# Delta-net layer with routed experts on eight cores: routing moved into the loop, 48 expert tiles, weight copies issued in a row

## The chip, the cores and the metric

One Trainium2 chip, eight cores, one launch. Each core takes one batch element of 2048 tokens and all the weights; nothing passes between cores. The metric is the device time in microseconds (us) of the slowest core.

## The reference

```python
# x: (8, 2048, 1024) float32; layer norm without scale, eps 1e-5
x = x + delta_net(layernorm(x))     # 16 heads of 64
x = x + moe(layernorm(x))           # 16 experts, top 2

# delta_net, per head and token t
K = K / max(norm(K), 1e-12);  b = sigmoid(x @ Wbeta + b_beta)
W_t = W_{t-1} + b_t * outer(v_t - W_{t-1} k_t, k_t);   o_t = W_t q_t;   out = O @ Wout

# moe
logits = x @ Wg.T + bg;  top 2, softmax over the two
gate, up = even and odd columns of x @ Wgu[e] + bgu[e]
gated = (clip(up, -7, 7) + 1) * min(gate, 7) * sigmoid(1.702 * min(gate, 7))
out = sum over the two experts of weight * (gated @ Wd[e] + bd[e])
```

## The kernel before

**The loop (lines 615 to 672 for TensorE, 875 to 911 for VectorE, 1155 to 1187 for ScalarE).** The 2048 tokens are 16 tiles of 128, and all of x stays in SBUF as float32 (x_sb). A pass i has eleven steps s, and each engine walks the same steps with its own list written out by hand. Pass i squares and applies the powers that invert the triangular matrix of tile i (square, apply_power, acc_power), runs the state recurrence of tile i-1 (state_read, solve, state_write_and_out, out_proj, residual_x) and projects tile i+1 (h_transpose, beta_proj, token_proj, q_proj, k_transpose, gram). GpSimd copies half of hft for the next tile (line 349) and adds the identity into tt (line 352). All large weights of this part are loaded once at the start, float32 to bf16 on the way, by GpSimd's queue.

**Routing (679 to 702, 918 to 1020, 1191 to 1209).** After the loop, pairs of tiles go through the second layer norm, a transpose, the logits, top 2 and the slot of each token in its expert, by 27 chained VectorE steps (semaphore s_rv). SP stores the normalised rows to h2d in DRAM (line 301), GpSimd scatters token numbers to idl (line 383). Ahead of both, GpSimd has issued five weight loads (366 to 374) and SP four bias loads (294, 295).

**Experts (713 to 749, 1031 to 1059, 1210 to 1229).** Sixteen experts with a fixed capacity of 512 slots (CAP), so 64 tiles of 128. Each expert's gate and up matmuls have 128x128 weights as the stationary operand and 512 tokens moving; the down matmuls have 128 tokens stationary and 512 columns moving, and a row of ones adds the bias bd. Token rows are gathered from h2d (line 406), transposed on TensorE (436) and copied to hfe (1026). Gate and down weights have two buffers, up weights one; the output tile outst has two, stored to oed by SP (line 324). VectorE and ScalarE each keep half of an output tile (1058, 1228).

**Combine (lines 419 to 429 and 1060 to 1067).** For each tile of tokens two gathers from oed, each into one of two buffers, two scaled additions into x_sb on VectorE, and a store of out after every fourth tile.

What sets the order: each engine runs its instructions in program order and waits on semaphores; DMAs issued by GpSimd run in one queue (q0 in the profile, which also casts), those of SP in another (q1), both on the same 16 DMA engines.

Of the kernel before, what the change touches and what calls it, by code (L numbers as in the profile page):

```python
# [15 lines left out]
D = 1024  # L16
# [3 lines left out]
NB = 4  # L20
TPB = 4
NC8 = 8
CAP = 512
SLT = 4
XG = ((0, 1), (1, 2), (2, 4), (4, 8), (8, 16))


def build():
# [13 lines left out]
    wgate_d = din("wgate", [E, 128, NC8, D])  # L42
    wup_d = din("wup", [E, 128, NC8, D])
    wd_d = din("wd", [E, 128, NC8, D])
    bgug_d = din("bgug", [E, 128, NC8])
    bguu_d = din("bguu", [E, 128, NC8])
# [3 lines left out]
    idl_d = nc.dram_tensor("idl", [E * CAP], I32, kind="Internal").ap()  # L50
    oed_d = nc.dram_tensor("oed", [E * CAP, D], BF16, kind="Internal").ap()
    xr = x_d.rearrange("(n p) d -> p n d", p=128)
    outr = out_d.rearrange("(n p) d -> p n d", p=128)

    st = contextlib.ExitStack()
    with st:
# [16 lines left out]
        x_sb = place("x_sb", NT * D, F32)  # L73
        iota_f = place("iota_f", 128, F32)
        iota_p = place("iota_p", 1, F32)
        colscr = place("colscr", 24, F32)
# [3 lines left out]
        ones1 = place("ones1", 128, BF16)  # L80
        bbeta_row = place("bbeta_row", 16, BF16)
        bg_row = place("bg_row", 16, BF16)
        wgt_sb = place("wgt_sb", NC8 * E, BF16)
        cw_sb = place("cw_sb", NT * E, F32)
        mark = top[0]
# [4 lines left out]
        wq_t = place("wq_sb", NC8 * D, BF16).rearrange("p (c f) -> p c f", f=D)  # L90
        wout_t = place("wout_sb", NC8 * D, BF16).rearrange("p (c f) -> p c f", f=D)
        wbeta_t = place("wbeta_sb", NC8 * H, BF16).rearrange("p (c f) -> p c f", f=H)
# [5 lines left out]
        junk = place("junk", D, BF16)  # L98
        hst = [place(f"hst{i}", D, BF16) for i in range(2)]
        hft = [place(f"hft{i}", NC8 * 192, BF16).rearrange("p (c w) -> p c w", w=192) for i in range(2)]  # L100
        kq = [place(f"kq{i}", 2048, BF16).rearrange("p (q r w) -> p q r w", q=8, r=2) for i in range(3)]
        ktok = [[place(f"ktok{i}{g}", 512, BF16) for g in range(2)] for i in range(3)]
        vch = [[place(f"vch{i}{s}", 512, BF16) for s in range(2)] for i in range(3)]
# [111 lines left out]
        s_oe = sem("s_oe")  # L215
        s_wo = sem("s_wo")
        s_res = sem("s_res")
        s_bc = sem("s_bc")
        s_onesU = sem("s_onesU")
        d_pre = sem("d_pre")  # L220
        s_rv = sem("s_rv")
# [1055 lines left out]
```

## Time and profile before

| | us |
|---|---|
| median of 3 runs (lowest, highest) | 1888.8 (1887.99, 1903.34) |
| the profiled execution's own time | 1890.96 |
| its span, core 2, the slowest | 1889.4 |
| spans of the eight cores | 1857.5 to 1889.4 |
| granted clock, die 0 and die 1 | 0.850 and 0.854 |

The page gives busy time as PE 1331.6 us (70% of the span), DVE 852.5, ACT 529.7, POOL 223.0. PE is TensorE's matmuls, PEld its weight loads, DVE VectorE, ACT ScalarE, POOL GpSimd, SP the engine that only issues DMAs. L724 is line 724. In the rows of windows the columns are: the window, its length, then busy time with the number of instructions of PE, PEld, DVE, ACT and POOL, the granted clock of TensorE as a share of the full one, the busy share of the 16 DMA engines and the GB/s written. In rows of groups, out<-in names tiles without their buffer numbers. "idle before" is time in which the engine did nothing just ahead of those instructions, with what ended it.

### The profile page before, as it was taken

The numbers are of one execution on the slowest core, as the hardware profiler recorded it, in microseconds if no ns is written. First come the engines' busy times: TensorE is split into PE (matmuls) and PEld (weight loads), VectorE is DVE, ScalarE is ACT, GpSimd is POOL, SyncE is SP. The second block draws the span as 40 slices with busy tenths as digits, with TensorE's granted clock in tenths as the row PEclk, the third lists the DMA queues.
The fourth block names the chain that finished last, engine by engine and source line by source line (L and its number), as shares of the span: only waits on it lengthen the run. The fifth ranks groups of instructions, "written<-read, shape, count | busy, mean of one in ns | idle before, by whom it ended". The sixth has DMA issues, their size and how long they took to land.

```text
span 1889.4 us, 39908 instructions; the slowest of 8 cores (1857.5 to 1889.4 us)
## 1 busy us (share of the span) xinstructions
PE 1331.6 (70%) x16304; PEld 732.1 (39%) x16304; DVE 852.5 (45%) x1832; ACT 529.7 (28%) x1025; POOL 223.0 (12%) x262
## 2 busy tenths in 40 slices
PE   3788888888888601216778978889888889889300
PEld 1555656665565401213333433334333334334100
DVE  2456565655666313643334433344433344434333
ACT  1445545554554301211112221122221122222000
POOL 1010010001001000221011110111110111110132
PEclk8789999999999755557889988899988999989755
DMA  9700000000000195332867778887778787773254
GB/s 174 185 3 3 3 3 3 3 3 3 3 3 3 19 167 72 34 23 45 154 138 139 140 145 157 155 143 135 147 154 158 151 145 143 142 153 71 64 164 150
DMA packets 46192, 174.86 MB, mean 93 GB/s; under 512 B 18880, under 2 KB 18880, under 8 KB 39360
## 3 DMA queue, kind: packets, MB, share of 16 engines
q0 software_dynamic: 17056, 134.35, 39.6%
q1 hardware_dynamic: 28960, 37.95, 7.8%
q8 instruction: 136, 2.23, 0.5%
q14 instruction: 40, 0.33, 0.1%
HBM read 252.02 MB, written 29.41 MB: 149 GB/s over the span
## 4 chain that ended last, share of the span: by engine, by line
PE 54%; DMA 21%; DVE 12%; ACT 5%; another core or an unknown queue 4%; issue 3%; POOL 1%; DVEq 0%; POOLq 0%; SPq 0%
DMA oed<-outst 13%; PE pb L724 12%; PE pb L726 12%; PE pb L742 8%; PE pb L566 5%; DMA hblk<-oed,dst_i 4%; PE pb L574 3%; DMA wq_sb<-wq 2%; PE pb L609 2%; PE pb L453 2%; PE pb L436 2%; PE pb L475 1%; PE pb L461 1%; DVE x_sb L1065 1%
## 5 line engine op out<-in xcount | busy, mean ns | idle before, releaser
L724 PE MATMUL pb<-hfe,gbuf 128*128 128x512 bf16 x1024 | 389.6, 380 | 0.9 <-DVE hfe L1026 0.9
L726 PE MATMUL pb<-hfe,ubuf 128*128 128x512 bf16 x1024 | 389.5, 380 | 0.0
L742 PE MATMUL pb<-wdbuf,gated 128*128 128x512 bf16 x1024 | 259.5, 411 | 129.8 <-DVE outst L1058 120.2
L742 PEld LDWEIGHTS pb<-wdbuf,gated 128*128 128x128 bf16 x1024 | 102.5, 104 | 265.6 <-issue 176.0
L1058 DVE CAST outst<-pb 128x512 bf16<-128x512 f32 x64 | 44.3, 692 | 336.6 <-DMA oed<-outst 209.5
L1218 ACT ACTIVATE sg<-g 128x512 bf16<-128x512 bf16 x128 | 80.6, 629 | 343.1 <-DVE g L1040 334.1
L1228 ACT ACTIVATE outst<-pb 128x512 bf16<-128x512 f32 x64 | 38.2, 597 | 401.2 <-DMA oed<-outst 216.3
L724 PEld LDWEIGHTS pb<-hfe,gbuf 128*128 128x128 bf16 x1024 | 100.4, 98 | 127.2 <-issue 8.8
L726 PEld LDWEIGHTS pb<-hfe,ubuf 128*128 128x128 bf16 x1024 | 100.4, 98 | 119.5 <-issue 1.1
L808 DVE TENSOR_TENSOR tt<-pb,tt 128x512 bf16<-128x512 f32 x160 | 110.1, 688 | 62.8 <-PE pb L475 62.3
L1091 ACT ACTIVATE mm<-pb 128x512 bf16<-128x512 f32 x160 | 95.3, 596 | 148.6 <-PE pb L453 148.0
L1040 DVE TENSOR_SCALAR g<-pb,bgug 128x512 bf16<-128x512 f32 x128 | 96.2, 751 | 86.3 <-PE pb L724 85.1
L352 POOL TENSOR_TENSOR tt<-mt,idrep 128x512 bf16<-128x512 bf16 x32 | 36.9, 1154 | 527.7 <-DVE mt L862 527.7
L406 POOL DMA_INDIRECT hblk<-h2d,eix_i x64 | 66.8, 1043 | 238.4 <-DMA eix_i<-idl 200.9
L1043 DVE TENSOR_TENSOR g<-g,sg 128x512 bf16<-128x512 bf16 x128 | 54.6, 426 | 89.0 <-ACT sg L1218 86.9
L1049 DVE SCALAR_TENSOR_TENSOR gated<-u,g 128x512 bf16<-128x512 bf16 x128 | 88.7, 693 | 4.5 <-DVE u L1045 0.2
L436 PE MATMUL pb<-id_bf,h_stage 128*128 128x128 bf16 x64 | 8.1, 306 | 116.3 <-DVE h_stage L948 116.3
L566 PE MATMUL pb<-wk_sb,hft 128*128 128x512 bf16 x256 | 80.8, 474 | 8.5 <-DMA wk_sb<-wk 7.9
L1222 ACT ACTIVATE u<-pb,bguu 128x512 bf16<-128x512 f32 x128 | 85.7, 670 | 0.0
L566 PE MATMUL pb<-wv_sb,hft 128*128 128x512 bf16 x256 | 63.8, 394 | 26.0 <-DVE ktok L838 18.7
L453 PE MATMUL pb<-mm,mt 64*64 64x64 bf16 x2560 | 75.5, 197 | 5.7 <-ACT mm L1091 4.8
L1094 ACT ACTIVATE mt<-pb 128x512 bf16<-128x512 f32 x128 | 76.8, 600 | 0.2
(162 smaller groups left out, 1817.9 us busy)
## 6 DMA issues: line engine op xcount, KB each, us to landing
gbuf<-wgate POOLq DMA_DIRECT2D x16, 2048.0 KB, 27.6
wdbuf<-wd POOLq DMA_DIRECT2D x16, 2048.0 KB, 14.1
ubuf<-wup POOLq DMA_DIRECT2D x16, 2048.0 KB, 16.1
oed<-outst SPq DMA_DIRECT2D x64, 256.0 KB, 12.9
out<-x_sb SPq DMA_DIRECT2D x4, 2048.0 KB, 7.5
x_sb<-x SPq DMA_DIRECT2D x1, 4096.0 KB, 33.4
wk_sb<-wk POOLq DMA_DIRECT2D x1, 2048.0 KB, 18.1
wv_sb<-wv POOLq DMA_DIRECT2D x1, 2048.0 KB, 31.3
```

Source lines behind the costliest of these rows:

```text
L453: mm = pe.matmul(psum[BA][HALF[r], js], cur_t[HALF[r], js], cur[HALF[r], js], start=(j == 0), stop=(j == 7))
L566: mm = pe.matmul(psum[bank][:, :], hft[t % 2][:, dc, 64 * g:64 * g + 128], w[:, dc, g * 512:(g + 1) * 512], start=(dc == 0), stop=(dc == N ...
L724: mg = pe.matmul(psum[j % 2][:, :], gbuf_t[sl][:, dc, j * 128:(j + 1) * 128], hfe_t[sl][:, dc, :], start=(dc == 0), stop=(dc == NC8 - 1))
L726: mu = pe.matmul(psum[2 + j % 2][:, :], ubuf_t[:, dc, j * 128:(j + 1) * 128], hfe_t[sl][:, dc, :], start=(dc == 0), stop=(dc == NC8 - 1))
L742: pe.matmul(psum[4 + dh][:, :], gated[:, fc * CAP + s * 128:fc * CAP + s * 128 + 128], wdbuf_t[sl][:, fc, dh * 512:(dh + 1) * 512], start= ...
L808: ve.tensor_tensor(out=acc, in0=psum[BC][:, :], in1=acc, op=ALU.add)._wait_ge(s_Tm, lvl(t, k, sub) + 1).then_inc(s_Te, 1)
L1040: ve.tensor_scalar(out=g1_scr[pj], in0=psum[pj][:, :], scalar1=bgug_col[sl][:, j:j + 1], scalar2=7.0, op0=ALU.add, op1=ALU.min)._wait_ge(s ...
L1049: ve.scalar_tensor_tensor(out=gated[:, j * CAP:(j + 1) * CAP], in0=u1_scr[pj], scalar=1.0, in1=g1_scr[pj], op0=ALU.add, op1=ALU.mult)._wai ...
L1091: ac.activation(out=mm_[sub][k % 2], in_=psum[BA][:, :], func=AF.Copy)._wait_ge(s_sqa, lvl(t, k, sub) + 1).then_inc(s_ea, 1)
L1094: ac.activation(out=mt_[sub][k % 2], in_=psum[BB][:, :], func=AF.Copy)._wait_ge(s_sqb, lvl4(t, k, sub) + 1).then_inc(s_eb, 1)
L1218: ac.activation(out=s_scr[pj], in_=g1_scr[pj], func=AF.Sigmoid, scale=1.702)._wait_ge(s_g1, n + 1).then_inc(s_sg, 1)
L1222: ac.activation(out=u1_scr[pj], in_=psum[2 + pj][:, :], func=AF.Identity, bias=bguu_col[sl][:, j:j + 1])._wait_ge(s_up, n + 1).then_inc(s_ ...
```

## The change

- **Routing** moves into the loop, which becomes passes -1 to 18: tile t is normalised and its logits are made in pass t+2, its top 2, slots and bias in pass t+3. Its PSUM bank is BX, the one that state_read and solve use, so state_read also waits for s_lc and s_bx. bn_stats and bn_aggr replace the sum, the ScalarE square and the variance in both layer norms. The bias bd is added to x in the loop, by one matmul of the token weights with bd for each half (bias_down, add_bias).
- **Memory.** Ten of the sixteen tiles of x (x_lo) are spilled to xsp in DRAM after their bias and come back at the end of the expert stage; their room takes weights.
- **Copies.** In passes 0 to 15 GpSimd issues 16 transfers right after the hft copy: down and up weights of expert i, DRAM to DRAM, float32 to bf16, in pieces of 128 rows of 2 KB written. In passes 13 to 15 it issues direct loads for expert 15 (from the float32 weights) and expert 0.
- **Index work.** From the counts, VectorE works out the expert of each of 48 tiles of 128 tokens and the row numbers of weights and tokens. A tile that has the expert of the one before it in its stream gets indices out of bounds, for which nothing is to move. Tiles past the last token get expert 15.
- **Expert stage.** 48 tiles in three interleaved streams (tiles 0 to 15, 47 down to 32, 16 to 31), each with one set of weight buffers. Gate and up matmuls have 128 tokens moving. Gate weights are gathered from float32 in pieces, up (with the biases behind them) and down from the bf16 copies. Four token blocks, four output tiles.
- **Combine.** 32 buffers, so no gather waits for an addition; every tile is stored by itself.

```diff
-CAP = 512
-SLT = 4
+NSP = 10
+NTL = 48
+REG = 2048
+NPC = 4
+            def precast(e, c):
+                rows, cols = slice(e * 128, (e + 1) * 128), slice(c % NC8 * D, (c % NC8 + 1) * D)
+                if c < NC8:
+                    gp.dma_start(out=wsd_d[rows, cols], in_=wd_d[e, c]).then_inc(d_pc[e // 4], 16)
+                else:
+                    gp.dma_start(out=wsu_d.bitcast(BF16)[rows, cols], in_=wup_d[e, c - NC8]).then_inc(d_pc[e // 4], 16)
...
+            for i in range(-1, NT + 3):
+                f = i + 1
+                if f < NT:
+                    gp.tensor_copy(hft[f % 2][:, :, 128:192], hft[f % 2][:, :, 0:64]
+                                   )._wait_ge(s_hTe, f + 1).then_inc(s_hA, 1)
+                if 0 <= i < NT:
+                    for s in range(8):
+                        precast(i, 2 * s)
+                        precast(i, 2 * s + 1)
+                if f < NT:
+                    for sub in range(2):
+                        gp.tensor_tensor(out=tt_[f % 2][sub], in0=mt_[sub][0], in1=idrep, op=ALU.add
+                                         )._wait_ge(s_Mt, 4 * f + 2 * sub + 2).then_inc(s_T0, 1)
...
+                if i >= 3:
+                    scatter_ids(i - 3)
+                if i == NT - 3:
+                    gp.wait_ge(d_sp, 16 * NSP)
+                    for h in range(2):
+                        load_gate(1, E - 1, h)
+                    load_up(1, E - 1)
+                if i == NT - 2:
+                    gp.wait_ge(s_q, 2 * NT)
+                    for h in range(2):
+                        load_gate(0, 0, h)
+                    load_up(0, 0)
+                    load_dn(0, 0)
+                if i == NT - 1:
+                    gp.wait_ge(s_gr, 4 * NT)
+                    load_dn(1, E - 1)
...
+            def gather_dn(n):
+                st_, _, tile = stream_of(n)
+                gp.indirect_dma_start(
+                    out=dn_w[st_], out_offset=None, in_=wsd_d,
+                    in_offset=IndirectOffsetOnAxis(ap=wdi_i[:, tile:tile + 1], axis=0),
+                    bounds_check=last_row, oob_is_err=False).then_inc(d_dn[st_], 16)
...
+            gp.wait_ge(s_ix, IX_RID)
+            gp.wait_ge(d_ids, 16 * 2 * NT)
+            gp.indirect_dma_start(
+                out=idg[0:NTL, :], out_offset=None, in_=idl_d.rearrange("(a b) c -> a (b c)", b=128),
+                in_offset=IndirectOffsetOnAxis(ap=rid_i[0:NTL, 0:1], axis=0)).then_inc(d_idg, 16)
...
+            for n in range(NTL):
+                if n + 3 < NTL:
+                    gp.wait_ge(s_up, 2 * n + 1)
+                    gather_gate(n + 3, 0)
+                if 1 <= n < NTL - 2:
+                    gp.wait_ge(s_dn, n)
+                    gather_dn(n + 2)
+                if n + 4 < NTL:
+                    gp.wait_ge(s_xp, n + 1)
+                    gather_h(n + 4)
+                if n + 3 < NTL:
+                    gp.wait_ge(s_up, 2 * n + 2)
+                    gp.wait_ge(s_g1, 8 * n + 8)
+                    gp.wait_ge(s_u1, 8 * n + 8)
+                    gather_up(n + 3)
+                    gather_gate(n + 3, 1)
...
+                if sub == 0 and t >= 1:
+                    pe.wait_ge(s_lc, t - 1)
+                    pe.wait_ge(s_bx, max(2 * (t - 2), 0))
...
+                    if 2 <= i <= NT + 1 and s == 7:
+                        r_transpose(i - 2)
+                    if 2 <= i <= NT + 2 and s == 8:
+                        r_logits_prefix(i)
+                    if 3 <= i <= NT + 2 and s in (9, 10):
+                        bias_down(i - 3, s - 9)
...
+                for f in range(4):
                     for dc in range(NC8):
+                        w0 = 4096 * h + 512 * dc + 128 * f
+                        rhs = hxT[n % 2][:, dc * 128:(dc + 1) * 128]
+                        first, last = (f == 0 and dc == 0), (f == 3 and dc == NC8 - 1)
+                        mg = pe.matmul(psum[2 * h][:, f * 128:(f + 1) * 128], gu_w[st_][:, w0:w0 + 128], rhs,
+                                       start=first, stop=last)
+                        mu = pe.matmul(psum[2 * h + 1][:, f * 128:(f + 1) * 128],
+                                       gu_w[st_][:, NC8 * D + w0:NC8 * D + w0 + 128], rhs, start=first, stop=last)
...
+            x_transpose(0)
+            for n in range(NTL):
+                gate_up(n, 0)
+                if n >= 1:
+                    down(n - 1)
+                if n + 1 < NTL:
+                    x_transpose(n + 1)
+                gate_up(n, 1)
+            down(NTL - 1)
...
+                    if 2 <= i <= NT + 1:
+                        if s == 0:
+                            r_stats(i - 2)
+                        elif s == 1:
+                            r_aggr(i - 2)
+                        elif s == 4:
+                            r_norm(i - 2)
+                        elif s == 8:
+                            r_logits(i - 2)
+                    if 3 <= i <= NT + 2:
...
+                        elif s == 8:
+                            top_counts(i - 3)
+                        elif s == 9:
+                            top_place(i - 3)
+                            add_bias(i - 3, 0)
+                        elif s == 10:
+                            add_bias(i - 3, 1)
```

## Rows read from the trace of the kernel before

**Rows 1.** Windows of four stages; columns as in the section on the profile.

```profile
64.00:653.00 589.00, 503.08 (x11847) 350.37 (x11847) 343.05 (x684) 298.50 (x602) 44.03 (x46) 0.94 0.04 12
653.00:870.00 217.00, 35.38 (x576) 30.43 (x576) 89.66 (x438) 27.77 (x81) 42.19 (x51) 0.51 0.57 77
870.00:1768.00 898.00, 767.67 (x3679) 336.54 (x3680) 360.37 (x636) 191.92 (x319) 91.18 (x114) 0.92 0.72 137
1768.00:1889.40 121.40, 0.47 (x2) 0.00 (x0) 41.89 (x33) 0.60 (x1) 36.96 (x32) 0.52 0.44 141
```

**Rows 2.** The same view: one pass of the loop, and its last stretch.

```profile
501.80:538.70 36.90, 31.87 (x755) 22.26 (x753) 22.30 (x46) 19.21 (x41) 2.89 (x4) 0.95 0.01 3
532.00:539.70 7.70, 6.47 (x127) 3.88 (x124) 7.68 (x19) 2.00 (x4) 2.31 (x2) 1.00 0.01 3
```

**Rows 3.** Chain of waits in order of time: start us, us, what.

```profile
521.77 1.89 PE pb L574 x32
...
670.69 61.66 another core or an unknown queue
...
1138.38 17.42 DMA oed<-outst
...
1248.83 3.45 PE pb L742 x16
```

**Rows 4.** DMA queues, 670 to 690 us: packets, MB, share of 16 engines.

```profile
q0 software_dynamic: 232, 3.34, 98.4%
q1 hardware_dynamic: 231, 0.01, 1.4%
```

**Rows 5.** DMA issues, whole span: KB each, median us from issue to landing.

```profile
oed<-outst SPq DMA_DIRECT2D x64, 256.0 KB, 12.9
out<-x_sb SPq DMA_DIRECT2D x4, 2048.0 KB, 7.5
```

**Rows 6.** Waits, from 1768 us on: us in total, times, longest.

```profile
DVE x_sb L1065 <- DMA hblk<-oed,dst_i: 71.4, 24, 6.9
```

**Rows 7.** Groups by form: count, busy us, mean ns, idle before, its releaser.

```profile
L1040 DVE TENSOR_SCALAR g<-pb,bgug 128x512 bf16<-128x512 f32 x128 | 96.2, 751 | 86.3 <-PE pb L724 85.1 <-issue 1.2
L1049 DVE SCALAR_TENSOR_TENSOR gated<-u,g 128x512 bf16<-128x512 bf16 x128 | 88.7, 693 | 4.5 <-DVE u L1045 0.2
L1218 ACT ACTIVATE sg<-g 128x512 bf16<-128x512 bf16 x128 | 80.6, 629 | 343.1 <-DVE g L1040 334.1 <-issue 9.0
L869 DVE TENSOR_TENSOR x_sb<-pb,x_sb 128x512 f32<-128x512 f32 x32 | 22.1, 689 | 14.7 <-PE pb L609 14.7
L928 DVE TENSOR_REDUCE rc<-x_sb 128x1 f32<-128x1024 f32 x16 | 18.7, 1211 | 0.0
L948 DVE TENSOR_SCALAR h_stage<-x_sb,rc 128x1024 bf16<-128x1024 f32 x8 | 7.0, 878 | 62.4 <-DMA h2d<-h_stage 61.8 <-DVE rc L942 0.6
L963 DVE TENSOR_SCALAR cw_sb<-lgt,rc 128x16 f32<-128x16 f32 x16 | 2.9, 226 | 0.0
```

**Rows 8.** Timeline: start us, us, engine, instruction, idle before it.

```profile
654.51 0.54 POOL L369 DMA_DIRECT2D wdbuf<-wd  x1
...
854.89 1.03 POOL L406 DMA_INDIRECT hblk<-h2d,eix_i  x1 [11.68 <-DMA eix_i<-idl]
857.52 0.95 POOL L406 DMA_INDIRECT hblk<-h2d,eix_i  x1 [0.30 <-issue]
858.46 1.01 PE L436 MATMUL pb<-id_bf,hblk 128*128 128x128 bf16 x8 [23.72 <-DMA hblk<-h2d,eix_i]
```

**Rows 9.** DMA queues, 1800 to 1850 us.

```profile
q0 software_dynamic: 1120, 3.67, 25.0%
q1 hardware_dynamic: 912, 3.60, 21.0%
```

**Rows 10.** Windows again: the first weight loads, and a stretch of the combine.

```profile
5.00:45.00 40.00, 15.07 (x57) 5.60 (x57) 7.34 (x15) 6.19 (x13) 2.46 (x5) 0.83 1.03 179
1800.00:1850.00 50.00, 0.00 (x0) 0.00 (x0) 17.98 (x14) 0.00 (x0) 16.91 (x14) 0.50 0.46 146
```

More of the change, by code:

```diff
@@ new lines, in sp_prog @@
+            for n in range(NTL):
+                tile = stream_of(n)[2]
+                sp.wait_ge(s_de[0], n + 1)
+                sp.wait_ge(s_de[1], n + 1)
+                sp.dma_start(out=oed_d[tile * 128:(tile + 1) * 128, :], in_=outst[n % 4]).then_inc(d_oe[n % 4], 16)
+                if n == NTL - 2:
+                    sp.wait_ge(s_dn, NTL - 2)
+                    for t in range(NSP):
+                        sp.dma_start(out=x_back[t], in_=xsp_d[t * 128:(t + 1) * 128, :]).then_inc(d_xb, 16)
@@ L335, in pool_prog @@
+            for j in range(NT):
+                t = (j + NSP) % NT
+                sp.wait_ge(s_y, 2 * j + 2)
+                sp.dma_start(out=out_d[t * 128:(t + 1) * 128, :],
+                             in_=xs(t) if t >= NSP else x_back[t]).then_inc(d_out, 16)
+            sp.wait_ge(d_out, 16 * NT)
         def pool_prog(gp):
@@ new lines, in down @@
+            def down(n):
+                st_, r, _ = stream_of(n)
+                pe.wait_ge(s_gated, 2 * n + 2)
+                pe.wait_ge(d_dn[st_], 16 * (r + 1) if st_ == 2 else 16 * (4 + r))
+                pe.wait_ge(s_de[0], n)
+                pe.wait_ge(s_de[1], n)
+                for fc in range(NC8):
+                    for dh in range(2):
+                        mm = pe.matmul(psum[4 + dh][:, :], gated[n % 2][:, fc * 128:(fc + 1) * 128],
+                                       dn_w[st_][:, fc * D + dh * 512:fc * D + (dh + 1) * 512],
+                                       start=(fc == 0), stop=(fc == NC8 - 1))
+                mm.then_inc(s_dn, 1)
@@ L772, in dve_prog @@
             ve.wait_ge(s_cst, 3)
-            ssum, ssq, mean, vpe, rstd, mrstd = [colscr[:, i:i + 1] for i in range(6)]
             def heads(ap):
@@ new lines, in out_half @@
+            def out_half(n):
+                if n >= 4:
+                    ve.wait_ge(d_oe[n % 4], 16 * (n // 4))
+                ve.tensor_copy(outst[n % 4][:, 0:512], psum[4][:, :])._wait_ge(s_dn, n + 1).then_inc(s_de[0], 1)
+            x_keep(0)
+            for n in range(NTL):
+                gate_half(n, 0)
+                if n >= 1:
+                    out_half(n - 1)
+                if n + 1 < NTL:
+                    x_keep(n + 1)
+                gate_half(n, 1)
+            out_half(NTL - 1)
@@ L1231, in build, with out_half @@
+            def out_half(n):
+                if n >= 4:
+                    ac.wait_ge(d_oe[n % 4], 16 * (n // 4))
+                ac.activation(out=outst[n % 4][:, 512:1024], in_=psum[5][:, :], func=AF.Copy
+                              )._wait_ge(s_dn, n + 1).then_inc(s_de[1], 1)
+            for n in range(NTL):
+                up_half(n, 0)
+                if n >= 1:
+                    out_half(n - 1)
+                up_half(n, 1)
+            out_half(NTL - 1)
         with nc.Block() as blk:
```

1090 lines of the change are left out of this document (558 added, 532 removed).

## The prediction, made before the change was run

> **What bounds the kernel now.** I read the stage windows first. They split the 1889.4 us into five stages: a start of 64 us, the attention loop of 589, a routing stage of 217, the expert stage of 898 and the combine of 121 [rows 1]. The loop and the experts are TensorE's: it is busy 503 of 589 us and 768 of 898. Routing is nobody's: PE 35 us, DVE 90, DMA share 0.57. So each stage is its own question.
>
> Loop: one pass takes 36.9 us with PE busy 31.9, DVE 22.3, ACT 19.2, and DMA almost idle at 0.01. In its last 7.7 us DVE has no gap (7.68 busy), and there PE waits for DVE's results [rows 2].
>
> Routing: the chain of waits holds one piece of 61.7 us. DVE can't overwrite h_stage until its store to h2d has landed, and that store is in SP's queue while five weight loads sit in GpSimd's. In 20 us of it the two queues moved 232 and 231 packets: one against one. The loads' packets carry 14 KB and take 1.36 us (98.4% of 16 x 20 us over 232); the others ahead of the store are tiny bias pieces, 0.01 MB in all [rows 3, 4].
>
> Experts: 64 tiles of 128 slots, 14.0 us each. The chain shows 17 us per expert in "DMA oed<-outst": two staging tiles, and a 256 KB store that takes 12.9 us to land behind the weight loads [rows 3, 5]. Combine: VectorE waits 71 us for gathers, of which only two are ever under way, since there are two buffers [rows 6].
>
> **The change part by part.**
>
> *Routing inside the loop.* The 217 us stage goes; its work is spread over passes 2 to 18. Per pass DVE gains two bn_stats and one aggregate (a sum of 1024 took 1.21 us), the normalisation (0.81 to 0.88), two additions of 128x512 (0.69 each) and some 20 small operations of 0.16 to 0.23 us, about 7.5 us in all; PE gains 8 transposes (0.6), 9 narrow and 3 prefix matmuls (0.7) and 2 of 512 columns (0.4), 1.8 us by the paces below [rows 7]. Most of DVE's share lies in its gaps (36.9 - 22.3 us). Not hidden is what falls into the gapless stretch: four small ones at steps 8 and 9 (0.7 us), placing (0.6), the first addition (0.69), then bias_down(1), which waits for that addition, and the second one, for which the next state_read waits (1.4 with hand-overs). That is 3.4 us, and 0.6 for PE's own work elsewhere: 4.0 a pass. Bounds: 1.8 (PE alone) and 9.3 (all of it). The sum: 13 passes (3 to 15) x 4.0 + 1.5 for pass 2 + 6 for pass 16 = 59.5, then two passes that hold only routing, whose small steps run one after another, 9 us each: the loop ends at 653 + 59.5 + 18 = 731.
>
> *The copies.* 16 passes x 16 transfers, each 512 KB of float32 read and 256 KB of bf16 written, DRAM to DRAM. GpSimd issues one in 0.54 us [rows 8], so 16 in a row cost 9 us at the head of the pass. Behind them on GpSimd stand the two additions into tt (wanted about 30 us later, since mt comes then), the two id scatters and the next pass's hft copy; none is late, so the row itself costs nothing. Cover gone (issuing at over 30 us a row), tt and with it apply_power would be late one for one. On the DMA engines the trace has no such copy. Nearest rows: 0.18 us for a packet of 3.9 KB (3.60 MB in 912 packets, 21.0% of 16 x 50 us) and 0.18 for 3.3 KB [rows 9]. A row reads 4 KB and writes 2 KB: 0.18 us if only the read counts, 0.29 if both do; 128 rows per engine and pass make 24 or 37 us. I take 30, between: reads alone ran at 358 GB/s here (179 written as bf16), on all cores at once [rows 10], and the write is extra. 30 is under 41, so the queue drains in each pass. SP's stores (h2d, spilled x) pass one packet for one, but against packets of 0.2 us, not 1.36: their landing stays far under the two passes that they have.
> For this the Trainium skill has a rule ("HBM Reference", Specifications (TRN2)): two cores share a stack and get about 358 GB/s each. If reads and writes both count, 12.6 MB a pass take 35 us and the experts start 9 us later than below; the start's 358 GB/s of reads agrees with the figure, and no run so far shows reads with writes.
>
> *The queue at the end of the loop.* GpSimd's queue is first in, first out, and the last id scatter (pass 18) stands behind the copies of 13 to 15 and five-sixths of two experts' weights. A 2 MB cast load is 11.7 us at 179 GB/s [rows 10]. Pass 13 starts near 581: copies to 612; last expert's gate and up (issued 621) to 645; copies 14 to 675; expert 0's three to 710; copies 15 to 740; the last expert's down to 752. So the ids are down at 753, not 731; the 26 index operations (6 to 8 us) are hidden in that. Then gather the id rows (4), transpose and combine (1.5), gather and transpose tokens (3.6 from issue to PE [rows 8], and 2): experts start at 765, against 870. Bounds by the copy prices: 750 and 775.
>
> *48 tiles.* A tile is now 128 matmuls of 128 columns, 16 of 512, 8 transposes. 32 of 128 columns with new weights each took 1.89 us in the loop, 59 ns: 7.56 us. 16 of 512: 3.45 [rows 3]. Transposes 0.6 (1.01 for the 8 at the lower clock [rows 8]; half of the array time goes at the full one). Four hand-overs at 0.1: 12.1 us, x 48 = 581. I keep 59 ns since there is no long wait to lower the clock; at the start, after idleness, the clock starts at its lower level, 1.2 of 2.4 GHz (routing's mean is 0.51 of full [rows 1]), 3 us more. DVE per tile: eight tensor_scalar on 128 columns at 0.35 (between 0.23 for 16 and 0.75 for 512), two clips 0.30, two products 0.43, two gated 0.69, x_keep 0.69, output 0.69: 7.0 us, ACT 4.2 [rows 7] (clip, product and copies by the same view). The chain behind a half (1.4 + 0.63 + 0.43 + 0.69 + hand-overs, 3.4) fits under the next half's 3.8. Last tile's chain and down: 7.
> Worked out from the reference's own inputs, each core fills 39 to 42 tiles and changes weights 14 or 15 times after the two preloads and the third stream's first load. A set is one cast load (11.7) and two plain ones of 2 MB (7.5 each, the landing of a 2 MB store [rows 5]): 26.7 us x 16 = 427, plus 48 x 1.65 for tokens and outputs, 506 of 581 us. Each stream is asked again only three tiles (36 us) later, so single changes hide; where two streams change in one round I allow 20 us in all. Stores have four buffers, 48 us, so the 17 us waits go. Experts end at 765 + 581 + 3 + 7 + 20 = 1376.
>
> *Combine.* 32 gathers without a wait on buffers: 32 x 1.27 = 41 us of issuing (0.95 and 0.30 between two [rows 8]), DVE 32 x 1.29 = 41; DMA 16.8 MB at 146/0.46 = 317 GB/s [rows 10] = 53 us, the largest. With 7 us to the first pair, 4 for the last store and 6 for the x rows that come back (5.2 MB, ahead of the last output store in SP's queue): 70. 1446; the profiled run was 1.6 us over its span, and 2 us over the median: 1448.
>
> **Rivals.** (a) *Copies set the pace*: reads, writes and eight cores together make a row of 16 take 45 to 50 us. Then they end near 64 + 16 x 45 + 70 = 854, experts start at 865: 1548. For it: no row has such traffic; against: 358 GB/s of reads. (b) *GpSimd paces the experts*: seven indirect issues a tile at 1.27 us are 9 us of 12 [rows 8]; if rows of 8 and 16 KB cost more to issue, or weights come late, a tile takes 15: +139, 1587. The Trainium skill's "SBUF — State Buffer" (Who interferes with whom) lets VectorE's copies hold back GpSimd's descriptors, which would push the same way. (c) *More is hidden*: passes at +1.8, copies at 24: experts at 735 and no stalls, 1398. (d) *The other side: DRAM to DRAM collapses.* A row of 16 over 67 us (188 GB/s, both directions) puts the expert start past 1206 and the whole past 1889; at 75 us, 64 + 1200 + 70 + 10 = 1344 start, 2027. Against: even the mixed routing stage moved 77 GB/s at share 0.57, which is 135 written. (e) *The skip doesn't skip*: if an index out of bounds still moves its row, 48 sets x 26.7 = 1282 + 79 replace 581: 2228.
>
> **How the numbers follow.** Forecast 0.53, own range 1415 to 1490 (pass +-1.5 us x 14, tile +-0.5 us x 48, tail +-10); (a) 0.18; (b) 0.14; (c) 0.07; (d) 0.04; (e) 0.03; within 1% (about what a measurement tells from no change) 0.01. Faster 0.92, same 0.01, slower 0.07. The range takes (a), (b) and nearly all of (c): 1395 to 1620.
>
> **What would show it.** Right: passes near 41 us; DMA share of 0.7 to 0.8 there with a gap in each pass; "DMA idl" or a GpSimd wait of some 20 us ahead of the experts; 59 ns between matmuls, tiles near 12.1 us, few waits for weights; no "DMA oed<-outst"; combine near 70. Wrong: DMA share at 1.0 all through the loop (a), GpSimd busy over 90% in the experts (b), 48 full sets of bytes (e), or a granted clock of half in the expert stage.

## The result, and the profile after

The changed kernel takes 2002.7 us (median of 4 runs, 1976.4 to 2120.4), the kernel before 1896.1 beside it on the same chip: ratio 1.052, 95% interval 1.038 to 1.065. Slower by 5%, where 1448 us and 0.92 for "faster" had been said. The profiled execution took 1976.4 us, its slowest core (core 3) 1974.8. In some runs the cores of one die are slower at a lower granted clock, here in the one of 2120.4 us; the ratios leave such runs out, and a time given for a kernel is the median of its runs unless the text says otherwise.

The stage windows of the kernel after, core 3: the loop, the wait behind it, the experts, the combine (window, length, busy time and instructions of PE, PEld, DVE, ACT, POOL, then granted clock, DMA share, GB/s written).

```profile
64.00:1100.00 1036.00, 637.33 (x12164) 442.83 (x12165) 429.51 (x1048) 307.54 (x633) 214.67 (x347) 0.74 0.86 89
1125.00:1203.00 78.00, 0.00 (x0) 0.00 (x0) 2.83 (x11) 0.00 (x0) 0.00 (x0) 0.50 0.42 25
1213.00:1911.00 698.00, 586.62 (x7288) 467.29 (x7288) 304.51 (x767) 195.49 (x529) 327.09 (x320) 0.95 0.66 168
1911.00:1974.00 63.00, 0.00 (x0) 0.00 (x0) 41.11 (x32) 0.00 (x0) 35.54 (x32) 0.53 0.87 301
```

Against the stages of [rows 1]: the routing stage is gone, experts and combine are shorter (698 for 898, 63 for 121), and the loop with the wait behind it takes 1150 us from where it took 589. One pass shows how; it is the pass of [rows 2] again, now with routing and copies:

```profile
457.31:522.76 65.45, 42.16 (x775) 28.91 (x775) 28.18 (x71) 19.64 (x41) 13.11 (x21) 0.73 0.88 78
```

65.5 us instead of 36.9; no engine is busy for two thirds of it, the clock is at 0.73 of full, and the DMA share is 0.88, not 1. So neither a queue that never drains nor an engine fills the pass. What TensorE waits for, passes 3 to 13 of core 3 (us in total, times, longest):

```profile
PE pb L571 <- issue: 36.1, 15, 6.1
PE pb L579 <- issue: 30.5, 7, 7.6
PE pb L680 <- POOL hft L441: 29.3, 11, 3.2
PE pb L593 <- issue: 28.4, 6, 8.2
PE pb L687 <- issue: 25.5, 4, 8.8
```

"issue" is time in which the profile shows nothing to wait for. Before, the same stretch had 1.0 us of it in all. It falls into the middle of groups that hold no wait. From the timeline of TensorE (start, length, then in brackets the idle time before), two of these places:

```profile
540.79 0.31 PE L593 MATMUL pb<-tt,mm 64*64 64x64 bf16 x8
546.50 0.37 PE L593 MATMUL pb<-tt,mm 64*64 64x64 bf16 x7 [5.40 <-issue]
...
554.60 0.32 PE L593 MATMUL pb<-tt,mm 64*64 64x64 bf16 x10
558.57 0.28 PE L593 MATMUL pb<-tt,mm 64*64 64x64 bf16 x6 [3.64 <-issue]
```

TensorE stops for 5.4 us after the eighth of sixteen matmuls of one group. Of the DMA queues (packets, MB, share of 16 engines), q8 carries instructions. In 543 to 546 us and in 554 to 557 it has one packet each, and none in 546 to 550:

```profile
q0 software_dynamic: 223, 0.41, 106.2%
q8 instruction: 1, 0.02, 1.9%
```

```profile
q8 instruction: 1, 0.02, 2.8%
```

Put beside each other, the 47 rows of TensorE's timeline from 64 to 1000 us with 2 us or more "<-issue" (222 us in all) and the ends of the q8 packets: 40 of the 47 stops end 0.8 to 2.2 us after such a packet. A moment picked at random between 64 and 1000 us lies that close behind such a packet only 14% of the time. So I take q8 to bring TensorE's instructions, 16 KB a packet through the same DMA engines, and the stops to be times in which TensorE has run out of them. That is read from timing; no run changes the fetch itself.

The wait behind the loop, from GpSimd's timeline: the last id scatter is issued at 1120, the gather of the list 83 us later.

```profile
1120.43 0.97 POOL L434 DMA_INDIRECT idl<-pay,dst_i  x1 [0.50 <-issue]
1203.46 0.90 POOL L505 DMA_INDIRECT idg<-idl,rid_i  x1 [82.07 <-DMA idl<-pay,dst_i]
```

Queue 0 empties only at about 1163, and then for 40 us there is not one packet on core 3, though the scatters haven't landed. That was the first hint that the packets of a scatter of 4-byte pieces don't show its whole price.

### The profile page after: what moved, and what is told of

Read it like the earlier page. It is cut to its first block, busy times and chain, and to the rows that moved or that the text cites. A ratio compares the mean times of both kernels' runs of the same rounds, so it can differ in the third digit from the quotient of the medians.

```text
span 1974.8 us, 46974 instructions; the slowest of 8 cores (1867.8 to 1974.8 us)
## 1 busy us (share of the span) xinstructions
PE 1256.5 (64%) x19698; PEld 928.4 (47%) x19698; DVE 815.0 (41%) x1979; ACT 514.2 (26%) x1185; POOL 599.1 (30%) x740
## 4 chain that ended last, share of the span: by engine, by line
PE 52%; issue 19%; DVE 9%; DMA 8%; another core or an unknown queue 7%; ACT 3%; POOL 1%; POOLq 0%; DVEq 0%; SPq 0%; ACTq 0%
PE pb L871 9%; PE pb L873 8%; PE pb L687 8%; PE pb L886 7%; PE pb L695 5%; DMA sa_gu<-wsu,wdi_i 3%; PE pb L571 3%; DMA wq_sb<-wq 2%; PE pb L593 2%; PE pb L579 2%; DMA sb_gu<-wsu,wdi_i 2%; PE pb L730 1%; PE pb L554 1%; PE pb L649 1%
## 5 line engine op out<-in xcount | busy, mean ns | idle before, releaser
L871 PE MATMUL pb<-hxT,sb_gu 128*128 128x128 bf16 x1024 | 131.8, 227 | 34.6 <-DMA sb_gu<-wsu,wdi_i 23.0
L871 PE MATMUL pb<-hxT,sa_gu 128*128 128x128 bf16 x1024 | 134.8, 229 | 17.6 <-issue 8.6
L873 PE MATMUL pb<-hxT,sa_gu 128*128 128x128 bf16 x1024 | 134.7, 229 | 12.3 <-issue 12.1
L871 PE MATMUL pb<-hxT,sc_gu 128*128 128x128 bf16 x1024 | 127.7, 222 | 18.1 <-issue 15.8
L873 PE MATMUL pb<-hxT,sb_gu 128*128 128x128 bf16 x1024 | 131.4, 227 | 10.5 <-issue 10.3
L873 PE MATMUL pb<-hxT,sc_gu 128*128 128x128 bf16 x1024 | 127.4, 222 | 9.4 <-issue 9.3
L593 PE MATMUL pb<-tt,mm 64*64 64x64 bf16 x2560 | 84.1, 209 | 64.2 <-issue 63.2
L871 PEld LDWEIGHTS pb<-hxT,sb_gu 128*128 128x128 bf16 x1024 | 104.2, 102 | 37.8 <-issue 37.6
L871 PEld LDWEIGHTS pb<-hxT,sa_gu 128*128 128x128 bf16 x1024 | 105.7, 103 | 25.3 <-issue 25.0
L873 PEld LDWEIGHTS pb<-hxT,sa_gu 128*128 128x128 bf16 x1024 | 105.6, 103 | 14.1 <-issue 13.7
L571 PEld LDWEIGHTS pb<-mm,mt 64*64 64x64 bf16 x2560 | 68.0, 123 | 93.5 <-issue 89.5
L871 PEld LDWEIGHTS pb<-hxT,sc_gu 128*128 128x128 bf16 x1024 | 101.5, 100 | 22.2 <-issue 21.8
L873 PEld LDWEIGHTS pb<-hxT,sb_gu 128*128 128x128 bf16 x1024 | 104.2, 102 | 15.7 <-issue 15.5
L695 PE MATMUL pb<-hft,wq_sb 128*128 128x128 bf16 x1024 | 92.9, 272 | 26.2 <-issue 21.0
L873 PEld LDWEIGHTS pb<-hxT,sc_gu 128*128 128x128 bf16 x1024 | 101.6, 99 | 14.3 <-issue 14.0
L593 PEld LDWEIGHTS pb<-tt,mm 64*64 64x64 bf16 x2560 | 68.0, 123 | 70.5 <-issue 70.0
```

The source lines that it names most:

```text
L571: mm = pe.matmul(psum[BA][HALF[r], js], cur_t[HALF[r], js], cur[HALF[r], js], start=(j == 0), stop=(j == 7))
L593: mm = pe.matmul(psum[BC][HALF[r], js], power[HALF[r], js], acc[HALF[r], js], start=(j == 0), stop=(j == 7))
L695: mm = pe.matmul(psum[bank][:, q * 128:(q + 1) * 128], wq_t[:, dc, p * 128:(p + 1) * 128], hft[t % 2][:, dc, 64 * g:64 * g + 128], start=( ...
L871: mg = pe.matmul(psum[2 * h][:, f * 128:(f + 1) * 128], gu_w[st_][:, w0:w0 + 128], rhs, start=first, stop=last)
L873: mu = pe.matmul(psum[2 * h + 1][:, f * 128:(f + 1) * 128], gu_w[st_][:, NC8 * D + w0:NC8 * D + w0 + 128], rhs, start=first, stop=last)
```

## The experiments

In all of them a pass is measured in the same way: the start of GpSimd's hft copy (L441 in the kernel after) in pass 14 less that in pass 3, over 11, and of that the median of the eight cores of the profiled execution. Before: 36.7 us. After: 67.5. In passes 1 and 2, which have copies but no scatters yet, the kernel after takes 53.4. The runs were made on several chips, each beside the kernel before on the same chip, so their ratios compare better than their times.

**e1_direct.** No copies; up and down are gathered from float32.

```diff
-                        precast(i, 2 * s)
-                        precast(i, 2 * s + 1)
...
-                    out=dn_w[st_], out_offset=None, in_=wsd_d,
+                    out=dn_w[st_], out_offset=None, in_=wd_d,
```

> No copies at all: the 256 DRAM-to-DRAM transfers are gone, and the expert stage gathers up and down from float32 as it does gate (up and down as one gather each of 32 KB rows, the biases as one more small gather). Theory F (TensorE's instruction fetches wait behind the copies on the shared DMA engines, so TensorE stops in the middle of groups and its clock falls): passes of 40 to 43 us instead of 43 to 76, TensorE's idle time ended by 'issue' in the loop below 20 us instead of some 250, granted clock in the loop back near 0.95, no wait of 80 us before the experts, total 1400 to 1500 us. Theory R (the routing in the loop, its chain on VectorE and its use of PSUM bank BX, is what stretches the passes): passes still above 50 us, total above 1650 us.

1814.7 us, ratio 0.956 (0.952 to 0.961), so faster than the kernel before. But the pass was 46.1 us, between what the two theories said, the total was in the range of the second, and 54 us of wait ahead of the experts stayed. Something in the routing costs 5 us more than I had worked out for it.

**e3_before_copies.** The kernel before with 16 copies a pass.

```diff
+                if t >= 1:
+                    for c in range(16):
+                        gp.dma_start(out=wsx_d[...], in_=(wd_d, wup_d)[c // NC8][e, :, k, :])
```

> The kernel before, unchanged but for 16 copies of the same size and kind at the head of each of passes 1 to 15 into a DRAM tensor that nobody reads. F: passes rise from 36.9 us to 50 to 70 us though no routing is in the loop, with TensorE stopped by 'issue', and the kernel ends 250 to 450 us later than before (2140 to 2340 us). R: passes stay at 37 to 39 us, total at most 1930 us.

2129.2 us, ratio 1.124 (1.117 to 1.131): copies alone lengthen a loop that has no routing, a little less than theory F had said. Passes 1 and 2 took 57.7 us, passes 3 to 13 47.6, so 11 us over before, where the changed kernel is 31 over. Of TensorE's 36 stops of 2 us or more in this loop (core 2), 33 end 0.8 to 2.2 us after an instruction packet.

**e4_half_row and e5_half_spread.** Only down is copied: 8 transfers in a row, or one after each of the first eight squares.

```diff
-                    for s in range(8):
-                        precast(i, 2 * s)
-                        precast(i, 2 * s + 1)
+                    for s in range(8):
+                        gp.wait_ge(s_sqa, 10 * i + s + 1)   # e5 only
+                        precast(i, s)
```

> Only the down weights are copied: 8 transfers in a row at the head of each pass, up gathered from float32. The copies then take some 28 us of each pass on the DMA engines, less than a pass of 41 us. F: TensorE is still starved while the row of 8 is in the engines: passes of 46 to 52 us, total 1520 to 1620 us. Theory S (the passes of the changed kernel are long only because 16 copies are more DMA work, 56 us, than a pass has, and the backlog grows): passes of 40 to 43 us, total 1400 to 1500 us.

> The same 8 copies a pass, but each waits for the square of its own step (eight steps of a pass), so that about one is in the engines at a time. F with a burst that does the harm: passes back to 41 to 44 us, 50 to 150 us faster than the row of 8. F where any copy traffic does the harm by its total: the same passes as with the row of 8, within 2 us. S: 40 to 43 us in both.

1943.5 us (1.023, 1.018 to 1.028) and 1855.9 (0.979, 0.973 to 0.985); passes of 59.0 and 50.8 us. Half the copies do most of the harm of all. That refutes S; but the row is also dearer than F had said (46 to 52), and spreading gives back less than all. In passes 1 and 2 the same copies gave 43.5 and 38.7. Whatever begins with pass 3 makes them dear.

**e2_spread.** All 16 copies, in pairs after the squares.

```diff
                     for s in range(8):
+                        gp.wait_ge(s_sqa, 10 * i + s + 1)
                         precast(i, 2 * s)
                         precast(i, 2 * s + 1)
```

> The changed kernel with its 16 copies a pass in eight pairs, each pair after the square of its own step. The copies are the same work, some 56 us of every DMA engine a pass, so no spreading makes them fit a pass of 41 us. If the burst at the head is what does the harm: passes of 45 to 50 us, total 80 to 200 us shorter. If what counts is that the engines are busy all the time: passes of 55 to 70 us as in the changed kernel, total within 2% of it (1960 to 2040 us).

1908.1 us, ratio 1.007 (1.002 to 1.012) against 1.052 for the row of 16; passes of 61.9. Neither account had it: the total moved as by the first, the passes as by the second.

**e6_big_rows.** The same bytes as 16 rows of 16 KB a transfer.

```diff
-                    gp.dma_start(out=wsd_d[rows, cols], in_=wd_d[e, c])
+                    gp.dma_start(out=wsd_d[rows, :], in_=wd_d[rows, :])   # 16 rows
```

> The changed kernel with each copy as 16 rows of 16 KB (32 KB read), the weights laid out by partition in DRAM: the same bytes and the same 16 transfers, one row of a transfer to each DMA engine. Theory W (a row of 2 KB has a price of its own, whatever its length): the 16 copies are done in 25 to 40 us instead of 56, passes of 44 to 52 us, total 100 to 300 us shorter. Theory B (the bytes set the price): still some 56 us a pass and a total within 3% of the changed kernel's 2003 us; TensorE's stops stay as long or get longer.

1980.5 us, ratio 1.045 (1.033 to 1.057), passes of 67.7. A row of 2 KB has no price of its own that shows here; theory B holds.

**e7_copies_alone.** All 256 copies behind the loop, with the engines idle.

```diff
+            gp.wait_ge(s_ids, 1)
+            for e in range(E):
+                for c in range(16):
+                    precast(e, c)
```

> All 256 copies moved behind the loop, issued in a row once the token numbers are there, with every other engine idle: the price of a copy by itself. If the price in the loop was made by the loop's own traffic: under 35 us for 16 copies, the whole block under 560 us. If it is the copies' own on eight cores at once: 50 to 60 us for 16 copies, 800 to 960 us for the block, total 2500 to 2750 us. The loop passes are 41 to 42 us in either case, as without copies.

2218.1 us in the profiled run, 2347.0 in the other. The block runs from 840 to 1456. A window in it, and GpSimd's timeline:

```profile
940.00:1300.00 360.00, 0.00 (x0) 0.00 (x0) 0.00 (x0) 0.00 (x0) 64.93 (x128) 0.50 1.03 110
```

```profile
892.80 4.54 POOL L413 DMA_DIRECT2D wsu<-wup  x8
896.85 0.99 POOL L411 DMA_DIRECT2D wsd<-wd  x1
997.98 3.56 POOL L411 DMA_DIRECT2D wsd<-wd  x7 [100.13 <-issue]
...
1150.97 3.55 POOL L411 DMA_DIRECT2D wsd<-wd  x7 [120.52 <-issue]
```

From 998 to 1151 GpSimd got room for 64 copies: 153 us, 38.3 us for 16. So eight cores copying without a pause write 110 GB/s each, 330 with the reads; both guesses (under 35, 50 to 60) missed. The loop passes were 44.3 us, with scatters and without copies. The Trainium skill's 358 GB/s per core ("HBM Reference", Specifications (TRN2)), with reads and writes both counted, agrees to 8%.

**e9_sync_copies.** The kernel before with uncast copies from SP's queue, 6 KB a row read and written.

```diff
+                sp.wait_ge(s_hTe, e + 2)
+                for c in range(16):
+                    sp.dma_start(out=wsx_d[...], in_=(wd_d, wup_d)[c // NC8][e, :, k, 0:768])
```

> The kernel before with 16 copies a pass (passes 1 to 15) that SP issues through its own queue, without a cast: 128 rows of 3 KB read and 3 KB written each, 6 KB a row in all as in the other copies. Theory F (whatever fills the DMA engines delays TensorE's instruction fetches): passes of 44 to 56 us with idle time of TensorE ended by 'issue', total 2000 to 2200 us. Theory G (it is GpSimd's software queue, its descriptors or the cast that holds the loop up): passes of 37 to 39 us, no 'issue' in the loop.

2055.0 us, ratio 1.085 (1.073 to 1.097), passes of 44.9 (55.4 in passes 1 and 2), with 62.3 and 29.7 us of "issue" at the two worst lines; 24 of 25 stops of 2 us or more end 0.8 to 2.2 us after an instruction packet (core 7). So it takes neither GpSimd's queue nor a cast. Whether the instruction packets wait for a busy DMA engine or for DRAM, which the same copies load, no run separates.

**e8_halves.** e1_direct with gate and up gathered in halves (the biases apart).

```diff
-NPC = 4
+NPC = 2
...
+                for c0, src, done in ((0, wgu_d, (d_g0, d_g1)), (NC8 * D, wup_d, (d_u0, d_u1))):
+                    gp.indirect_dma_start(
+                        out=gu_w[st_][:, c0 + 4096 * h:c0 + 4096 * (h + 1)], out_offset=None, in_=src,
```

> The kernel without copies (e1_direct), with gate and up gathered in halves of 16 KB rows, each half asked for as soon as the half of the tile three back is through: up starts half a tile earlier, TensorE's first half needs only half of up, and GpSimd issues 7 gathers a tile instead of 9. The loop stays as it was (41 us a pass). If TensorE's waits for weights (134 us on the slowest core) come from the late start of the load: they fall to under 90 us and the total by 30 to 80 us, to 1735 to 1785 us. If the loads are as long as the memory allows whatever their order: within 1% of 1815 us.

1745.4 us (1901.7 for the kernel before beside it), in the range of the first guess, but not for its reason: on the slowest core the waits for weights were still 124 us or more (134 in e1), where under 90 had been said. The wait ahead of the experts fell from 54 to 31 us, and TensorE's "issue" stops at the gate and up matmuls from 89 to 48. The edit also changes the size and number of the gathers, so what made the gain stays open. Its passes of 45.1 us are what the next three runs compare with.

**e10_no_spill and e11_ids_late.** What are the 5 us of e1? Either is e8_halves with one thing taken out of the loop.

```diff
# e10
-                    sp.dma_start(out=xsp_d[(t - 1) * 128:t * 128, :], in_=xs(t - 1)).then_inc(d_sp, 16)
# e11
-                if i >= 3:
-                    scatter_ids(i - 3)
...
+            for t in range(NT):
+                scatter_ids(t)
             last_piece = gp.to_reg(E * 128 * NPC - 1)
```

> e8_halves without the spill of ten x tiles (512 KB a pass from SBUF to DRAM by SP, from the end of pass 3 on); at the end the input x comes back in its place, so these tiles of the output lack the attention and the bias. Without copies a pass took 41.6 us before the first spill (pass 3) and 46.4 us on average over passes 3 to 13. If the spill's traffic is what makes the 5 us: passes of 41 to 43 us from pass 4 on, total 1680 to 1710 us. If it is the routing's own waits or the id scatters: still 45 to 47 us.

> e8_halves with all 32 id scatters (128 pieces of 4 bytes each) issued after the loop instead of one pair a pass. If the scatters are what makes the 5 us a pass: passes of 41 to 43 us; if the spill or the routing's own waits: still 45 to 47 us. The wait ahead of the experts tells the price of a scatter: 30 to 50 us for the last few of the loop so far; with 32 in a row, 6 to 10 us each, 190 to 320 us in all.

Passes of 48.0 without the spill, 3 us more than with it: it isn't that. The total was 1817.6 us. Without the scatters 40.9 or 41.0 us on every core, the very number of the prediction, in a total of 1835.6, since the scatters then stand ahead of the experts (one run each). So the scatters cost 4.2 us a pass here; loops with scatters and without copies lie between 44.3 (e7) and 48.0 (e10). One pass of e11 (core 0), beside the one of after:

```profile
460.69:501.33 40.64, 32.64 (x769) 23.83 (x775) 27.99 (x71) 19.48 (x41) 2.91 (x4) 0.92 0.06 22
```

Passes 3 to 13 in a row, e8_halves (core 5) above e11 (core 0):

```profile
172.52:678.71 506.19, 395.33 (x8525) 272.00 (x8525) 309.91 (x781) 215.20 (x451) 55.95 (x59) 0.86 0.09 19
174.36:624.03 449.67, 362.03 (x8459) 263.57 (x8525) 308.05 (x781) 214.25 (x451) 34.15 (x37) 0.91 0.06 22
```

Over half of the 56 us between these cores is slower matmuls (PE 395 us busy for 362, granted clock 0.86 for 0.91). Stops behind instruction packets are not the rest: the loops of e1 and e8 have 6 and 5 stops of 2 us or more, and one in each ends right after such a packet. What a scatter holds up there is not shown.

And e11 shows what scatters in a row do. From 740 to 760 us core 0 has one instruction packet and nothing else on its DMA engines. TensorE ran a few instructions at a time there; GpSimd had issued 24 of the scatters between 672 and 702.

```profile
DMA packets 1, 0.02 MB, mean 1 GB/s; under 512 B 0, under 2 KB 0, under 8 KB 0
q8 instruction: 1, 0.02, 25.2%
```

```profile
753.08 0.26 PE L589 MATMUL pb<-tt,mm 64*64 64x64 bf16 x1 [0.36 <-issue]
753.88 0.25 PE L589 MATMUL pb<-tt,mm 64*64 64x64 bf16 x1 [0.54 <-issue]
754.70 0.27 PE L589 MATMUL pb<-tt,mm 64*64 64x64 bf16 x3 [0.57 <-issue]
756.33 0.27 PE L589 MATMUL pb<-tt,mm 64*64 64x64 bf16 x2 [1.35 <-issue]
```

25.2% of 16 x 20 us is 81 us for a packet that takes 1 us else (1.1% of 16 x 403 us over 69 packets in the loop before: 1.0). The short stops are another thing: there are over ten of them from 742 to 760 us, and one packet. No run here explains them.

**e12_wide_ids.** e8_halves with list entries of 64 bytes.

```diff
-    idl_d = nc.dram_tensor("idl", [E * REG, 2], BF16, kind="Internal").ap()
+    idl_d = nc.dram_tensor("idl", [E * REG, 32], BF16, kind="Internal").ap()
...
-                        in_=pay[:, 2 * t:2 * t + 2], in_offset=None).then_inc(d_ids, 16)
+                        in_=pay[:, 2 * t:2 * t + 32], in_offset=None).then_inc(d_ids, 16)
```

> e8_halves with the id list in rows of 64 bytes instead of 4: the same 32 scatters of 128 pieces, the list 2 MB instead of 128 KB. If it is the size of the piece that makes a scatter dear (some 10 us each in landing, 5 us of a pass): passes of 41 to 43 us instead of 46, under 15 us between the last scatter and the gather of the list instead of 20 to 50, total 1650 to 1700 us. If it is the number of pieces or the scatter as such: no change, 1735 to 1755 us.

1675.9 us, ratio 0.887 (0.880 to 0.895), passes of 41.2, and 5 us from the last scatter to the gather of the list:

```profile
758.36 0.96 POOL L438 DMA_INDIRECT idl<-pay,dst_i  x1 [0.30 <-issue]
763.50 0.92 POOL L505 DMA_INDIRECT idg<-idl,rid_i  x1 [4.18 <-DVE cmp L1216]
```

With entries of 64 bytes the scatters cost next to nothing in the pass (41.2 for 40.9). GpSimd no longer waits for the scatter at all but for VectorE's index work. The wide entry changes two things at once, the bytes of a piece and the distance between entries (sixteen no longer lie in 64 bytes); no run separates them.

**e13_copies_ids_late.** The changed kernel with the scatters behind the loop (the edit of e11).

> The changed kernel with its copies, but with all id scatters behind the loop. If copies and scatters add up: passes 3 to 13 of 60 to 64 us instead of 67. If the copies alone already keep the instruction fetches as late as they get: within 1 us of 67. If the scatters, waiting in the queue behind the copies, are most of it: under 56 us.

Passes of 47.8 us, so the last guess. Two runs gave 1795 and 1942 us; the profile is of the first, with 146 us ahead of the experts for the scatters in a row. All of TensorE's 37 stops of 2 us or more in this loop (core 7) end 0.8 to 2.2 us after an instruction packet.

**e14_row_wide_ids, e16_spread_wide_ids, e15_half_wide_ids.** The changed kernel with wide entries (the edit of e12); the same with the copies in pairs (e2); e12 with down copied in single spread transfers (e5).

> The changed kernel, row of 16 copies and all, with the id list in rows of 64 bytes instead of 4; nothing else. If the small pieces, landing late among the copies, are most of what stretched its passes: passes 3 to 13 of 47 to 54 us instead of 67 and an end of the loop 150 to 250 us earlier, total 1700 to 1850 us, faster than the kernel before. If the copies do it with any transfer behind them: passes of 62 us or more, total 1940 to 2000 us.

> As e14_row_wide_ids, with the copies in pairs after the squares of the first eight steps. With 4-byte ids spreading gave 95 us. If what spreading saved was the scatters' place behind a full queue: within 1% of e14_row_wide_ids now. If the burst itself starves TensorE: again 60 to 120 us faster than the row.

> e12_wide_ids with the down weights copied in the loop, one transfer of 256 KB after each of the first eight squares, and gathered as bf16. The copies cost 2 to 6 us a pass (30 to 90 us), and a set of weights is 29 us of DMA instead of 35, which takes 40 to 80 us of waits out of the expert stage: 1640 to 1710 us, within 2% of e12_wide_ids (1676 us). Clearly better only if a spread copy costs nothing now that the scatters are cheap.

All on one chip, before at 1911.7: e14 1770.0 us, ratio 0.930 (0.922 to 0.937), passes of 50.9; e16 1718.6, ratio 0.900 (0.895 to 0.905), passes of 50.5; e15 1610.5, ratio 0.843 (0.838 to 0.848), passes of 42.8. The one changed size turns the 5% loss into a 7% gain. Spreading takes another 3% off by the medians, 2% by the fastest runs (1742.5 and 1712.0), which is neither of the two amounts expected: the median pass is the same within 0.4 us, but on its slowest core e14 has passes of 54.1, the slowest core of e16 50.5, and its last scatter is out 46 us earlier (917, 963). e15 came in under its range; its pass is 1.6 us longer than that of e12, which ran on another chip. It is the best kernel: here are its loop, experts and combine (core 7).

```profile
64.00:790.00 726.00, 559.99 (x12199) 389.67 (x12199) 437.25 (x1104) 306.65 (x637) 151.00 (x221) 0.86 0.54 90
806.00:1535.00 729.00, 593.49 (x7280) 479.29 (x7280) 302.95 (x764) 194.41 (x527) 326.35 (x321) 0.92 0.77 166
1535.00:1604.00 69.00, 3.61 (x16) 1.50 (x16) 43.31 (x37) 1.30 (x3) 37.34 (x32) 0.58 0.87 314
```

## Why the prediction was wrong

**Routing in the loop, 40.9 us a pass: right for the instructions.** e11 has 40.9, and TensorE's wait for the first addition of bd is 24.5 us over its 11 passes, 2.2 a pass; that addition is one of the pieces that the sum had counted as not hidden. The step that failed stands in the paragraph on the copies: "the two id scatters ... none is late, so the row itself costs nothing". I priced a scatter and a copy at what GpSimd needs to issue them, and asked only who waits for GpSimd. There the step was nearly right: in the changed kernel TensorE waits 29 us for the hft copies of 11 passes, 22 before. The price is in what the transfers do on the way to their landing. For the scatters it stood in the trace of before. This is the chain of waits behind the last of four scatters of 128 pieces of 4 bytes, which GpSimd issued from 836.5 us on:

```profile
840.26 11.65 DMA idl<-tid_i,dst_i
```

From 838 to 852 us the 16 DMA engines were busy for 1.3% of the time. Over 11 us to land at most four times 512 bytes on idle engines should have raised the question what else it holds up. There it came in a stage that had TensorE idle anyway.

**The copies, 30 us a pass: near, where scatters don't disturb them; the harm they do was missing.** The rows of queue 0 over passes 3 to 13 in after (core 3, 740 us), e13 (core 7, 590 us) and e14 (core 7, 580 us):

```profile
q0 software_dynamic: 26063, 46.28, 75.3%
```

```profile
q0 software_dynamic: 25393, 46.55, 62.9%
```

```profile
q0 software_dynamic: 25576, 45.58, 60.2%
```

Share times length over the passes that fit into it (11.0, 11.0 and 10.7) is what queue 0 kept each DMA engine busy in a pass: 50.7 us in after, 33.7 in e13, 32.6 in e14. Core 3 of e13 has 26. With 4-byte scatters in the queue the same copies take half as much again. The 30 came from a reading that was off. The window of the first loads wrote 179 GB/s, but part of that was x, stored as it is read: the cast loads of queue 0 were 6.0 of the 7.2 MB, so reads ran at 330 GB/s and not at 358. At 330 for reads and writes together, a row of 16 takes 38 us, which is what e7 measured with eight cores copying at once.

"The queue drains in each pass" held (share 0.88), and it didn't matter: what was missing is that TensorE stops in the middle of its groups when the engines are full. That cost 6.9 us a pass (e13 over e11: 47.8 - 40.9), more in the first passes, and was in no rival. Pass 14 starts at 625 us in e11 and at 750 in e13 (medians of the cores), so copies alone make the loop 125 us late. e14, with the copies and wide entries, is still a clear gain.

**The sum of a pass.** 36.7 before; +4.2 for routing (e11), +6.9 for the copies (e13), +19.7 for the scatters among the copies: 67.5. Without copies the scatters cost 4.2 (e8 45.1 against 40.9). So the two are far from adding. Among scatters the copies keep their queue busy for longer (50.7 us for 33.7), and the instruction packets become slower too: from 3 to 13 they take 1.46 us on average in after, up to 7.0, and 1.06 in e13 and before. In e13 they are as quick as before, so there they are late because they start late. TensorE's matmuls run slower as well: in the windows above the granted clock is 0.73 in a pass of after and 0.92 in one of e11, and PE is busy 42.2 us (775 matmuls) where e11 needs 32.6 (769).

**Ids at 753 us, experts at 765: came at 1203 and 1213.** Some 390 us of this are the loop's end (1120 for 731), the rest is the scatters' landing, which I had given nothing beyond the queue. With wide entries e12 has its last scatter out at 758 and the list's gather at 763.5, and e15's first transposed tokens are at 806.5.

**48 tiles at 12.1 us: right for TensorE's work, short for the stage.** PE was busy 587 us, against 581. The stage had 111 us without it, where I had allowed 30. The waits of core 3 and of core 6 in the same stage:

```profile
PE pb L871 <- issue: 35.6, 76, 1.2
PE pb L873 <- issue: 31.7, 66, 1.1
```

```profile
PE pb L554 <- DMA hblk<-h2d,ids_i: 8.9, 2, 5.3
PE pb L871 <- DMA sb_gu<-wsu,wdi_i: 7.6, 2, 4.4
```

Core 3 has 67 us of stops of about 0.5 us each, core 6 has none that shows; another 31 us of core 3 are waits for up weights. Cores 0 to 3 have the short stops in this run, 4 to 7 don't; in e7 core 5 has 68 us. They don't come from the copies, which e7 had finished. Their cause stays open.

**Combine 70: 63.** The 32 gathers without waits behaved as worked out, a little better.

**The skip skips.** q0 moved 197.5 MB in all. Less the copies (67.1), the attention's weights (8.4), tokens (12.6) and the combine's gathers (8.4) that leaves 101 MB, or 16 sets of 6.3 MB.

**The rivals.** (d), the side on which it ended, had asked for passes above 67 us because DRAM-to-DRAM copies collapse; the length was met, the cause not (e7: 38 us for 16). (a), the copies as the pace, looked for a DMA share of 1.0 and 45 to 50 us for a row of 16; queue 0 is busy that long only where scatters run among the copies. (b), GpSimd setting the pace of the experts, isn't seen: it was busy 327 of 698 us. (c) hid more than there was. Whether VectorE's copies hold GpSimd back no run here shows. What the rivals lacked was a client of the DMA engines that no line of the kernel issues.

Shown by a run with one thing changed: that 4-byte scatters cost some 4 us a pass without copies (e11, e12), and most of the loss with them (e13, e14); that copies alone lengthen the loop (e3, e13). Shown by timing only: that TensorE's stops among copies are late instruction packets. Open: how a scatter lengthens a loop without copies, why it keeps other packets waiting while the DMA share reads 0, and why copies cost more in the first passes (e3: 57.7 us, then 47.6) than later.

## What to carry to other kernels

Before moving DMA work beside a busy TensorE, list who else uses those engines: the instruction queue is in these profiles with few bytes, one 16 KB packet for each 6.3 us of a loop of 40.9 us passes. Price an indirect DMA by its landing, not by its issue or its bytes; 4-byte pieces scattered to DRAM are the dearest traffic here, and padding them sixteenfold took 12% off the changed kernel. And when copies and something else both moved, take each out alone: in passes 3 to 13 the suspect with 4000 times the bytes made by itself a quarter of what was added to e11's pass.

## What the hardware showed that I had not expected

- A packet of 16 KB of instructions took 81 us beside scatters of 4-byte pieces on otherwise idle DMA engines, and 1.0 us in the kernel before.
- 32 scatters of 128 pieces of 4 bytes, most of them in a row, took from 891 us to 1104 in e13, 6.7 us each if the copies and loads ahead of them are counted in; from about 1016 us on core 7 has no DMA packet. With 64 bytes, in e12 and e15, the last one delays nothing; in e14 and e16, behind the copies, GpSimd waits 16 and 13 us for it.
- GpSimd could issue 113 copies in a row and then stood still for 100 us; after that it got room for 64 at a time (e7).
- Eight cores copying DRAM to DRAM at once write 110 GB/s each (e7, rows of 2 KB). Rows of 16 KB left the pass as it was (67.7 us in e6, 67.5 after).
